# Cross-attention for 16 sequences: text softmax split between VectorE and ScalarE, reordered loads and transposes, 128-column key loads

## The diff under test

- The exponential of the text softmax: before, ScalarE ran four activations with the maximum as bias and the sum as a second output. Now VectorE subtracts the maximum into SBUF, ScalarE runs one exponential over all four tiles, and VectorE sums. TensorE's waits that guarded the PSUM banks go by the subtraction (`l_sub`). ScalarE does the exponential in step 2, ahead of that step's loads, and not in step 3.
- ScalarE issues the load of x in step 6 and the values' loads in step 7, both were in step 2.
- The transposes of the maxima come before the second half of the projection; row step 9 comes before the last value products, after their sums.
- The column products take 128 columns of the key operand as the stationary one, 8 more than the 120 keys (of the next head, or of a zeroed pad), and write 128 partitions, of which 120 are read.

```diff
--- before.py
+++ after.py
@@ -124,7 +124,8 @@
         q_rest = [sb(f"q_rest{i}", [P, Q2], F32) for i in range(2)]
 
         qpack = [sb(f"qpack{i}", [R_ALL, H, Q2], BF16) for i in range(2)]
-        kpack = [sb(f"kpack{i}", [R_ALL, H, TOK2], BF16) for i in range(2)]
+        kflat = [sb(f"kpack{i}", [R_ALL, H * TOK2 + P - TOK], BF16) for i in range(2)]
+        kpack = [k[:, 0:H * TOK2].rearrange("r (h t) -> r h t", h=H) for k in kflat]
         v_sb = [[sb(f"v_sb{i}{u}", [P, 2 * C], F32) for u in range(2)] for i in range(2)]
         sempack = [sb(f"sempack{i}", [P, Q2], BF16) for i in range(3)]
         sem_low = sb("sem_low", [P, Q2], BF16)
@@ -166,7 +167,8 @@
         q_mm, q_hi, q_rs, q_mid, q_low = (sem(n) for n in ("q_mm", "q_hi", "q_rs", "q_mid", "q_low"))
         v_mm, v_done, v_zero = sem("v_mm"), sem("v_done"), sem("v_zero")
         g_mm, g_done = sem("g_mm"), sem("g_done")
-        l_mm, l_maxed, l_exped, l_recip, l_normed = (sem(n) for n in ("l_mm", "l_maxed", "l_exped", "l_recip", "l_normed"))
+        l_mm, l_maxed, l_sub, l_exped = (sem(n) for n in ("l_mm", "l_maxed", "l_sub", "l_exped"))
+        l_sum, l_recip, l_normed = sem("l_sum"), sem("l_recip"), sem("l_normed")
         pT_mm, pT_done, sem_mm = sem("pT_mm"), sem("pT_done"), sem("sem_mm")
         s_hi, s_rest, s_mid, s_pack, s_low = (sem(n) for n in ("s_hi", "s_rest", "s_mid", "s_pack", "s_low"))
         sq_mm, sq_max = sem("sq_mm"), sem("sq_max")
@@ -175,6 +177,8 @@
         ln_done, r_done, nu_done = sem("ln_done"), sem("r_done"), sem("nu_done")
         h_mask, hs_done = sem("h_mask"), sem("hs_done")
         o_mm, o_done, xb_done = sem("o_mm"), sem("o_done"), sem("xb_done")
+
+        k_pad = sem("k_pad")
 
         D_PACK = [16 * SLOTS, 16 * SLOTS, 32 * SLOTS]
 
@@ -433,7 +437,7 @@
             def semantic(p, fin):
                 need(pe, pT_done, p + 1)
                 need(pe, o_done, TILES * (p - 3) + 2 if fin else 0)
-                need(pe, l_exped, p + 1)
+                need(pe, l_sub, p + 1)
                 need(pe, g_done, p // 2 + 1)
                 for u in range(2):
                     mm = pe.matmul(PJ[1][:, S * u:S * (u + 1)], g_all[:, 2 * p + u].rearrange("p r n -> p (r n)")[:, 0:P],
@@ -475,11 +479,13 @@
                     need(pe, d_semrow, 16 * (p + 1))
                     need(pe, d_mrow, 16 * (p + 1))
                     need(pe, d_const, 16 * 2)
+                    need(pe, k_pad, 2)
                 for u in range(2):
                     need(pe, exped, 20 * p + 2 * (s - 1) + u + 1)
                     for j in range(2):
                         h = 2 * s + j
-                        pe.matmul(ST[u][0:TOK, S * j:S * (j + 1)], kpack[p % 2][:, h, TOK * u:TOK * (u + 1)],
+                        at = TOK2 * h + TOK * u
+                        pe.matmul(ST[u][:, S * j:S * (j + 1)], kflat[p % 2][:, at:at + P],
                                   qpack[p % 2][:, h, S * u:S * (u + 1)], start=(j == 0), stop=False, skip_group_check=True)
                 for u in range(2):
                     there, sel = (slice(64, TOK), sel_a) if u == 0 else (slice(0, N), sel_b)
@@ -487,7 +493,7 @@
                               sempack[p % 3][:, S * u:S * (u + 1)].unsqueeze(1).broadcast_to((P, 2, S)),
                               start=False, stop=True, skip_group_check=True).then_inc(st_mm, 1)
 
-            def value_products(p, m):
+            def sums(p, m):
 
                 n = 5 * p + m
                 need(pe, exped, 20 * p + 4 * m + 4)
@@ -500,6 +506,10 @@
                                            pt[(2 * m + b) % 4][u][:, S * j:S * (j + 1)],
                                            start=(b == 0), stop=True, skip_group_check=True)
                 mm.then_inc(z_mm, 1)
+
+            def value_products(p, m):
+
+                n = 5 * p + m
                 if m == 0:
                     need(pe, d_v[p % 2], 80 * (p // 2 + 1))
                 need(pe, nu_done, n)
@@ -518,7 +528,7 @@
                 if t == 0:
                     need(pe, hs_done, 3 * p + 3)
                     need(pe, d_wout, 16)
-                    need(pe, l_exped, min(p + 4, PAIRS))
+                    need(pe, l_sub, min(p + 4, PAIRS))
                     need(pe, pT_done, min(p + 3, PAIRS))
                     need(pe, s_rest, min(p + 3, PAIRS))
                     need(pe, o_done, TILES * p)
@@ -560,6 +570,7 @@
             def iteration(i):
                 cur, old, fin, nxt = kinds(i)
                 if fin:
+                    sums(i - 2, 4)
                     value_products(i - 2, 4)
                 if nxt:
                     queries(i + 1)
@@ -575,18 +586,22 @@
                     if nxt and s == 8:
                         semantic(i + 1, fin)
                     if old and s in (3, 5, 7, 9):
+                        sums(i - 1, (s - 3) // 2)
+                    if cur and s == 9:
+                        rows(i, 9)
+                    if old and s in (3, 5, 7, 9):
                         value_products(i - 1, (s - 3) // 2)
-                    if cur:
+                    if cur and s < 9:
                         rows(i, s)
                     if old:
                         columns(i - 1, s)
                     if i == 0:
                         for item in FILL[s]:
                             filler(item)
+                if cur:
+                    maxima_T(i)
                 if fin:
                     project(i - 2, 1)
-                if cur:
-                    maxima_T(i)
 
             for i in range(PAIRS + 2):
                 iteration(i)
@@ -670,13 +685,8 @@
                 act.activation(parts[1], q_rest[c % 2][:, 0:w], ACT.Copy).then_inc(q_mid, 1)
 
             def text_exp(p):
-                act.wait_ge(l_maxed, p + 1)
-                need(act, pT_mm, p)
-                need(act, l_normed, p)
-                for t in range(TILES):
-                    e = act.activation(l_exp[:, t, :], PJ[t // 2][:, T * (t % 2):T * (t % 2 + 1)], ACT.Exp,
-                                       bias=l_max[:, t:t + 1], accum_out=l_den[:, t:t + 1])
-                e.then_inc(l_exped, 1)
+                act.wait_ge(l_sub, p + 1)
+                act.activation(l_exp[:, :, :], l_exp[:, :, :], ACT.Exp).then_inc(l_exped, 1)
 
             def text_probs_out(p):
                 act.wait_ge(pT_mm, p + 1)
@@ -755,8 +765,6 @@
                     if nxt and s == 1:
                         q_high(i + 1, 2)
                         q_middle(i + 1, 2)
-                    if nxt and s == 3:
-                        text_exp(i + 1)
                     if nxt and s == 6:
                         text_probs_out(i + 1)
                     if nxt and s == 8:
@@ -765,13 +773,15 @@
                         sem_middle(i + 1)
                     if old and s in (3, 5, 7, 9):
                         reciprocals(i - 1, (s - 3) // 2)
+                    if nxt and s == 2:
+                        text_exp(i + 1)
                     if old:
                         softmax_exp(i - 1, s)
                     if cur and s < SLOTS:
                         pack_last_keys(i, [s])
-                    if i + 2 < PAIRS and s == 2:
+                    if i + 2 < PAIRS and s == 6:
                         load_queries(i + 2)
-                    if cur and i >= 2 and s == 2:
+                    if cur and i >= 2 and s == 7:
                         load_values(i)
                     if i == 0:
                         for item in FILL[s]:
@@ -804,13 +814,19 @@
 
             def text_max(p):
                 dve.wait_ge(l_mm, p + 1)
-                need(dve, l_exped, p)
-                dve.tensor_reduce(l_max[:, :].rearrange("p (u t) -> p u t", u=2),
-                                  PJ2[:, :].rearrange("p (u x) -> p u x", u=2)[:, :, 0:2 * T].rearrange(
-                                      "p u (t k) -> p u t k", t=2), AX_X, ALU.max, negate=True).then_inc(l_maxed, 1)
+                logits = PJ2[:, :].rearrange("p (u x) -> p u x", u=2)[:, :, 0:2 * T].rearrange("p u (t k) -> p u t k", t=2)
+                dve.tensor_reduce(l_max[:, :].rearrange("p (u t) -> p u t", u=2), logits, AX_X, ALU.max,
+                                  negate=True).then_inc(l_maxed, 1)
+                dve.wait_ge(l_maxed, p + 1)
+                need(dve, pT_mm, p)
+                dve.tensor_tensor(l_exp[:, :, :].rearrange("p (u t) k -> p u t k", u=2), logits,
+                                  l_max[:, :].rearrange("p (u t) -> p u t", u=2).unsqueeze(3).broadcast_to((P, 2, 2, T)),
+                                  ALU.add).then_inc(l_sub, 1)
 
             def text_norm(p):
                 dve.wait_ge(l_exped, p + 1)
+                dve.tensor_reduce(l_den[:, :], l_exp[:, :, :], AX_X, ALU.add).then_inc(l_sum, 1)
+                dve.wait_ge(l_sum, p + 1)
                 dve.reciprocal(l_rec[:, :], l_den[:, :]).then_inc(l_recip, 1)
                 dve.wait_ge(l_recip, p + 1)
```

(2 more changed lines are left out.)

## The program it belongs to

```
q = x @ Wq                                  # x: 16 sequences x 256 x 320, 20 heads of 16
k_text, v_text = text @ Wk, text @ Wv       # 77 text tokens of 512
k_ip, v_ip     = ip @ Wk_ip, ip @ Wv_ip     # 43 further tokens of 512
text_out = softmax(q_h k_text_h^T / 4) v_text_h               # per head
text_probs = softmax(q k_text^T / 4)                          # over all 320 channels, per sequence
sem = (text_probs @ text) @ ip^T / 4
ip_out = (softmax(q_h k_ip_h^T / 4 + 0.5 sem) * spatial_mask) v_ip_h
out = (text_out + ip_out) @ Wout + bout + x
```

## Baseline

| | before |
|---|---|
| median of 3 runs | 487.03 us (483.49 to 487.46) |
| profiled execution, its own time | 484.45 us |
| its span | 482.4 us |
| mean granted TensorE clock | 0.943 |
| TensorE matmul, busy | 426.8 us (88%) |
| TensorE weight loads, busy | 278.2 us (58%) |
| VectorE / ScalarE / GpSimd, busy | 182.6 / 208.4 / 124.9 us |
| chain that ended last | PE 77%, issue 7%, ACT 4%, SPq 3%, ACTq 3%, DVE 2%, DMA 2% |
| load of 120 keys (L482), one | 141 ns |
| load of 128 queries (L457), one | 99 ns |

### Its profile

The page is one execution under the profiler, slowest core; times in us unless marked ns, Lnnn a source line. Parts: engine busy times, 40 slices in busy tenths (PEclk is TensorE's granted clock), DMA queues, the critical chain, the costliest instruction groups (busy, mean ns, idle before and its releaser), DMA issues.

```text
span 482.4 us, 10723 instructions
## 1 busy us (share of the span) xinstructions
PE 426.8 (88%) x4320; PEld 278.2 (58%) x4320; DVE 182.6 (38%) x324; ACT 208.4 (43%) x429; POOL 124.9 (26%) x129
## 2 busy tenths in 40 slices
PE   5879999999799797996999799979998969969855
PEld 2779697775456365644665566656565646534433
DVE  0213342222345435644454346445354634530111
ACT  1334432222356535743465456437345724633720
POOL 0314340000202260334034312522161323223232
PEclk9999999999789989999799899989998988996988
DMA  8898694323648839576756777596948374141141
GB/s 304 292 239 119 162 173 101 134 104 132 137 105 137 152 95 207 123 186 182 112 124 176 202 129 108 173 216 114 183 123 149 102 193 129 50 139 45 44 175 54
DMA packets 65108, 70.28 MB, mean 146 GB/s; under 512 B 26962, under 2 KB 53234, under 8 KB 64922
## 3 DMA queue, kind: packets, MB, share of 16 engines
q1 hardware_dynamic: 48740, 47.61, 45.3%
q10 hardware_dynamic: 16320, 22.00, 15.5%
HBM read 25.01 MB, written 10.16 MB: 73 GB/s over the span
## 4 chain that ended last, share of the span: by engine, by line
PE 77%; issue 7%; ACT 4%; SPq 3%; ACTq 3%; DVE 2%; DMA 2%; POOL 1%; DVEq 0%
PE PJ L532 10%; PE NZ L499 8%; PE SQ L457 8%; PE ST L482 7%; PE NU L510 7%; PE ST L486 5%; PE PJ L322 5%; PE NU L399 4%; PE NZ L399 4%; PE PJ L414 3%; PE ST L356 3%; PE SQ L461 2%; PE PJ L337 2%; PE PJ L439 1%; PE ST L361 1%
## 5 line engine op out<-in xcount | busy, mean ns | idle before, releaser
L843 DVE TENSOR_REDUCE m_neg<-SQ 128x8 f32<-128x616 f32 (+1 forms) x160 | 97.6, 652 | 104.4 <-PE SQ L461 104.4
L706 ACT ACTIVATE space<-ST 120x512 f32<-120x512 f32 x160 | 86.5, 593 | 90.9 <-PE ST L486 90.5
L944 POOL TENSOR_TENSOR space<-space,mask_sb 128x512 f32<-128x512 f32 (+1 forms) x24 | 26.1, 1088 | 201.3 <-DMA space<-space 201.3
L532 PE MATMUL PJ<-wout_sb,space 64*128 64x320 f32 x320 | 56.9, 507 | 20.9 <-issue 14.2
L482 PE MATMUL ST<-qpack,kpack 101*120 101x256 bf16 x320 | 53.4, 290 | 14.3 <-issue 10.7
L457 PEld LDWEIGHTS SQ<-kpack,qpack 96*128 96x128 bf16 x640 | 42.2, 99 | 31.0 <-issue 25.0
L532 PEld LDWEIGHTS PJ<-wout_sb,space 64*128 64x128 f32 x320 | 36.9, 221 | 36.8 <-issue 22.5
L457 PE MATMUL SQ<-kpack,qpack 96*128 96x120 bf16 x640 | 55.1, 220 | 2.0 <-DVE m_neg L843 1.8
L482 PEld LDWEIGHTS ST<-qpack,kpack 101*120 101x120 bf16 x320 | 36.2, 141 | 21.3 <-issue 14.5
L499 PE MATMUL NZ<-space,cfs 120*32 120x256 f32 x640 | 44.6, 397 | 0.0
L510 PE MATMUL NU<-space,v_sb 120*32 120x256 f32 x640 | 43.5, 391 | 0.0
(11 more groups left out here) (63 smaller groups left out, 483.3 us busy)
## 6 DMA issues: line engine op xcount, KB each, us to landing
qpack<-q SPq DMA_DIRECT2D x96, 128.0 KB, 4.7
space<-space SPq DMA_DIRECT2D x32, 256.0 KB, 4.1
kpack<-kp SPq DMA_DIRECT2D x96, 60.0 KB, 3.1
xT_sb<-xT ACTq DMA_DIRECT2D x7, 768.0 KB, 4.9
space<-xr SPq DMA_DIRECT2D x8, 640.0 KB, 4.1
out<-space SPq DMA_DIRECT2D x8, 640.0 KB, 6.4
v_sb<-vt_d ACTq DMA_DIRECT2D x16, 192.5 KB
qpack<-q SPq DMA_DIRECT2D x96, 32.0 KB, 3.4
```

Of the source, the lines that this page charges most:

```text
L532: mm = pe.matmul(PJ[u][:, 0:C], hs[p % 2][half, kb, P * t:P * (t + 1)], wout_sb[half, kb, :], start=(kb == 0), stop=(kb == 4))
L706: act.activation(pt[s % 4][u], ST[u][0:TOK, :], ACT.Exp).then_inc(exped, 1)
L843: done = dve.tensor_reduce(there, b[:, :, :, t0:t1], AX_X, ALU.max, negate=True)
```

## Expected

The prediction took TensorE, 88% busy, to bound the kernel. Its terms, -14.2 - 5 - 5 - 2 - 1 + 6 + 2, gave about -19 us, to 468 us, range 454 to 482.

## Timing with the edit

The edit saved 2.8% of the run time.

The kernel after takes 471.85 us (median of 4 runs, 469.2 to 474.28), beside 485.72 us for the kernel before in the same comparison (483.49 to 487.46): ratio 0.9716, 95% interval 0.9645 to 0.9787. It is faster by 2.8%. The profiled execution has a span of 470.3 us, against 482.4.

A forecast was written before the change was run, and what follows sets the result against it.

The forecast's parts named there:

- the whole 14.2 us of the projection's wait: TensorE's wait before the output projection, for the text exponential, in five iterations: all 14.2 us taken off.
- About 5 us for the slow projections: Output projections on TensorE that ran slow, one taking 5.70 us instead of 2.89: about 5 us taken off.
- 5 us for the earlier transposes: Column products' longest waits, read as waits for the row of maxima: transposing first takes off about 5 us.
- 2 us for the earlier ninth row step: Row step 9 on TensorE, earlier: about 2 us taken off where no projection hid the maximum.
- ScalarE's issue ahead of the semantic evacuation: Value loads, about 3 us of ScalarE issue, delay VectorE's last maximum and the transposes: 1.2 us charged in five iterations.
- VectorE's two extra passes: Extra VectorE work in the new text softmax: 2 us charged.
- the 128-column loads: Column products' key loads, 99 ns for 128 columns against 141 ns for 120, but overlapping matmuls: 1 us taken off.

## Looking back

### Why the prediction was right, and where its sum was off

The forecast was 468 us (454 to 482), faster with a chance of 0.84. Measured were 471.85 us, 2.8% below the kernel before.

The main cause of the measured gain is the one that the prediction named: TensorE's output projection no longer waits for the text exponential. Before, ScalarE reached that exponential only after about 4 us of issuing loads, and the projection stood 14.2 us in five iterations; four of those projections then ran wholly or partly at the lower clock (5.70, 4.65, 4.65 and 4.46 us instead of 2.96). In the trace after, the wait is gone and the projection's busy time fell from 56.9 to 49.0 us, 22 us in all. With the new text softmax alone (loads, order and 120 columns as before), the kernel took 471.28 us against 484.56 us for the kernel before, a ratio of 0.9744 beside 0.9716 for the full change: the whole gain, within the noise. With the later loads alone it took 477.58 against 485.45 us: they also free the projection, but the column products' wait doubles to 22.4 us.

Point by point:

- Taking off the whole 14.2 us of the projection's wait was right. "About 5 us for the slow projections" was too small: 7.9 us.
- That the column products' wait at step 0 would shrink by 5 us for the earlier transposes and 2 us for the earlier ninth row step: this is the step that failed. The wait, 10.7 us before, rose to 18.9 us. The mechanism behind the estimate was right: with the old order put back in the kernel after the wait was 25.4 us and the kernel took 479.51 us, so the two reorderings together are worth 6.5 us of wait and 7.7 us of time there, against my 5 + 2. The failure was to hold everything else about that wait constant. The moved loads of x and values now share the DMA engines with the copies inside SBUF that pack the keys and queries and regroup the value sums, ahead of the row of maxima that these products read: the regrouping took 6.1 us to land (median), and 4.1 before. With the same load instructions moving only 16 partitions (the later pairs are then computed from old data), the wait was 5.3 us and the kernel took 467.95 us. The bytes at this place thus cost 13.6 us of wait, though only about 4 us of time that the runs can't tell from noise, since other waits grew. They had no term in my sum: I charged the loads only for ScalarE's time.
- For ScalarE's issue ahead of the semantic evacuation I charged 1.2 us in each of five iterations: the transposes' wait showed, but rose only from 1.2 to 3.8 us, not by 6. And about 1.8 us of the 3.8 aren't ScalarE's: in two iterations VectorE's split of the maxima took 1.27 and 1.16 us beside GpSimd work, not 0.33.
- For VectorE's two extra passes I charged 2 us: no run shows it. The maximum and the subtraction take 0.48 us each in a step where the projection still starts unhindered.
- For the 128-column loads I took off 1 us: one load fell from 141 to 100 ns; with 120 columns put back the kernel took 473.21 us, 1.4 us more, inside the spread. Consistent, not shown. The Trainium skill, TensorE: Matmul & The Clock Gate, section "Weight-path perf modes", says that the fast weight load is on for exactly 128 weights of a type other than FP32. The traces agree: 120 bf16 columns 141 ns, 128 columns 99 to 100 ns.

So the right total is in part luck. The column products came out 15.2 us worse than my sum had them (8.2 us more wait instead of 7 less). Three terms that were too pessimistic paid for 8.3 us of it: the slow projections 2.9, ScalarE's hold 3.4, and VectorE's 2 if its passes cost nothing. What was left shows when drops are compared: I forecast one of 19 us, from 487.03, and measured was 13.9 us, from 485.72; the forecast time looks closer, 4 us low, because the kernel before was itself 1.3 us lower in the second comparison.

The new order on TensorE has a value that hangs on the loads. With late loads it is worth 7.7 us. With the loads back in step 2, the kernels with the new order and 128 columns (467.95 us, span 468.1) and without them (471.28 us, span 467.4) can't be told apart (ratios 0.9637 and 0.9744, intervals overlapping): there the columns wait 5.2 or 7.6 us only, and the transposes 6.0 or 2.9. Put together, the later loads made a wait which the new order then shortened, and no run shows that the two add to the softmax's gain. Whether the best mixture is faster than the full change stays open; the 468 us with the loads back has an interval (0.9549 to 0.9725) that overlaps the one of the full change (0.9645 to 0.9787).

### What to carry to other kernels

When an engine both computes and issues DMAs, read the chain of waits for what stands behind its issues: here about 4 us of issues ahead of a 1.3 us exponential cost TensorE 22 us, and a softmax whose exponential stands ahead of those issues, and whose subtraction out of PSUM is all that TensorE waits for, removed it without moving any load. Placing the exponential first would have been enough in the trace after: at 221.88 it was done, 3.2 us before the projection started. The earlier guard wasn't tested by itself. When a load is moved to a later step, price its bytes against what the DMA queues carry there and who waits for the last transfer of that stage, not only the issuing engine's time. A wait in the trace before may be used as a gain only if no other part of the change touches what ends it.

### What the runs showed of the hardware

A small VectorE subtraction can take four times its length while GpSimd works. The split of the maxima took 326 ns as median and 1271 ns at most in the kernel after; with the late loads moving only 16 partitions, five of its eight executions fell beside GpSimd work and the median was 1157 ns. The source view of that line in the kernel after and in the kernel with small loads (ns min/median/max):

```profile
L868 DVE TENSOR_TENSOR m_parts<-m_neg,m_parts x8: 324/326/1271, 116.4 to 414.8; 128x160 bf16<-128x160 f32 x8
```

```profile
L873 DVE TENSOR_TENSOR m_parts<-m_neg,m_parts x8: 324/1157/1390, 116.5 to 412.2; 128x160 bf16<-128x160 f32 x8
```

In the timeline of the kernel with small loads, GpSimd's subtraction ends at 244.96 and VectorE's, begun 0.18 us after GpSimd's, ends at 245.14; TensorE's transposes start right behind.

```profile
243.80 1.16 POOL L957 TENSOR_TENSOR sem_low<-sem_rest,sem_mid 128x512 bf16<-128x512 f32 x1
243.98 1.16 DVE L873 TENSOR_TENSOR m_parts<-m_neg,m_parts 128x160 bf16<-128x160 f32 x1
```

The Trainium skill, SBUF — State Buffer, section "SBUF: two separate sides", states that a VectorE operation with two SBUF inputs and a GpSimd operation that reads SBUF take a shared port pair as an exclusive lock, and that the later one blocks until the first is done. This pair of rows agrees: the subtraction that VectorE began second ended only behind GpSimd's. It ended 0.18 us behind it, though, and not the full 0.33 us that it takes alone.

TensorE's clock fell to its lower level (1.2 of 2.4 GHz) behind some waits and not behind others. In the kernel before, the projection behind a 3.82 us wait ran at a granted clock of 0.51 and took 5.70 us instead of 2.96. Of two waits at the same place there, 2.50 and 2.51 us long, the one was followed by a projection of 4.65 us at 0.63 and the other by one of 2.96 us at 1.00. Behind a wait of 1.46 us at the transposes in the kernel with small loads it took 4.65 us. In the kernel after, behind a wait of 1.47 us at the columns, the clock stayed at full: the granted clock is the third column from the right in this view of three stretches, before, in and behind that wait.

```profile
210.00:212.70 2.70, 2.70 (x17) 1.00 0.94 298
212.70:214.20 1.50, 0.04 (x1) 1.00 0.86 261
214.20:220.00 5.80, 5.79 (x96) 1.00 0.60 157
```

So the length of one wait didn't decide it. The mean clock was 0.937 to 0.954 in the seven runs of the kernel before that stand beside the later loads alone, 0.943 to 0.953 in the four runs of those, and 0.957 to 0.967 in the four runs of the full change. With the later loads alone, the projection's waits had in part become columns' waits.
